# Three weight loads asked for by ScalarE instead of SyncE

### What is the reference?

```python
h = gelu(embedding @ W0 + b0); h = gelu(h @ W1 + b1)
att = softmax(h @ W2 + b2)                      # 128 x 8
agg_w = einsum('bk,koi->boi', att, weight)      # 64 x 64 for each sample
y = einsum('boi,bih->boh', agg_w, x) + (att @ bias_k)[:, :, None]
y = y.reshape(-1, 1024)
probs = softmax(y @ W_router.T); top 2 of 8 experts, weights made to sum to 1
out = y @ W_base.T + b_base + sum over the two experts of weight * (y @ A.T) @ B * 2
return x + out.reshape(x.shape)
```

### What was edited?

The three requests leave SyncE's list and stand at the head of ScalarE's program, ahead of its first wait. Sizes, tiles, semaphores and all that follows a load stay.

```diff
             sp.dma_start(keep_sb[:], keep).then_inc(keep_in, 16)
             sp.dma_start(xT_sb[:, 1:4, :].rearrange("p b n -> p (b n)"), xT_units[0][:, XBLOCK:]
                          ).then_inc(first_xT_in[1], 16)
-            sp.dma_start(w_stage[:, 1, :], wide_blocks[2]).then_inc(b21_in, 16)
             for r in range(GROUPS):
                 rows = slice(r * GROUP_ROWS, r * GROUP_ROWS + KERNELS)
                 sp.dma_start(mix_w_sb[rows, :], mix_w[r * KERNELS:(r + 1) * KERNELS, :]).then_inc(mix_w_in, 16)
-            sp.dma_start(b12_sb[:], wide_blocks[1]).then_inc(b12_in, 16)
-            sp.dma_start(b22_sb[:], wide_blocks[3]).then_inc(b22_in, 16)
...
+            act.dma_start(w_stage[:, 1, :], wide_blocks[2]).then_inc(b21_in, 16)
+            act.dma_start(b12_sb[:], wide_blocks[1]).then_inc(b12_in, 16)
+            act.dma_start(b22_sb[:], wide_blocks[3]).then_inc(b22_in, 16)
             act.wait_ge(first_xT_in[0], 16)
             first_x_high("A11")
```

### Where does the old version spend its time?

One profiled execution on the slowest core, in us unless ns is written; L12 is line 12 of the kernel. 1 busy time (PEld: TensorE's weight loads), 2 busy tenths in 40 slices (PEclk: granted clock), 3 DMA queues, 4 the chain that ended last, 5 costly groups with the idle time before them and its releaser, 6 DMA issues.

```text
span 964.3 us, 18723 instructions
## 1 busy us (share of the span) xinstructions
PE 940.7 (98%) x6705; PEld 935.2 (97%) x6705; DVE 698.6 (72%) x1552; ACT 332.0 (34%) x662; POOL 87.0 (9%) x134
## 2 busy tenths in 40 slices
PE   5998999999999999999999999999999999999997
PEld 5997999999999999999999999999999999999996
DVE  4978777777777687767687767677767677767785
ACT  5543333333323333323333323333323333333331
POOL 0001000001001001101010101010101010100100
PEclk9999999999999999999999999999999999999999
DMA  7415343444343534443434443444434344434334
GB/s 264 175 45 134 113 117 107 124 99 111 111 131 90 133 90 110 114 131 92 129 91 108 119 126 98 124 97 109 123 116 107 114 115 107 111 111 123 99 89 110
DMA packets 34945, 111.33 MB, mean 115 GB/s; under 512 B 13008, under 2 KB 13264, under 8 KB 30448
## 3 DMA queue, kind: packets, MB, share of 16 engines
q1 hardware_dynamic: 25712, 77.55, 22.0%
q0 software_dynamic: 9216, 33.56, 21.0%
HBM read 75.37 MB, written 35.65 MB: 115 GB/s over the span
## 4 chain that ended last, share of the span: by engine, by line
PE 94%; DVE 2%; DMA 1%; ACT 1%; issue 1%; SPq 0%; DVEq 0%
PE ps L400 24%; PE ps L404 24%; PE ps L402 24%; PE ps L457 9%; PE ps L434 3%; PE ps L435 3%; PE ps L436 3%; DMA w_stage<-in_wide 1%; PE ps L470 1%; PE ps L426 0%; PE ps L427 0%; ACT w_hi L661 0%; DVE t_lo L937 0%; PE ps L473 0%; DVE x_sb L930 0%
## 5 line engine op out<-in xcount | busy, mean ns | idle before, releaser
L400 PE MATMUL ps<-w_hi,x_hi 128*128 128x290 f32 x1552 | 464.1, 299 | 12.6 <-DVE w_lo L937 9.8
L402 PE MATMUL ps<-w_lo,x_hi 128*128 128x290 f32 x1552 | 461.1, 297 | 0.0
L404 PE MATMUL ps<-w_hi,x_lo 128*128 128x290 f32 x1552 | 460.2, 297 | 0.0
L400 PEld LDWEIGHTS ps<-w_hi,x_hi 128*128 128x128 f32 x1552 | 294.0, 189 | 14.9 <-issue 10.6
L404 PEld LDWEIGHTS ps<-w_hi,x_lo 128*128 128x128 f32 x1552 | 293.8, 189 | 0.0
L402 PEld LDWEIGHTS ps<-w_lo,x_hi 128*128 128x128 f32 x1552 | 293.7, 189 | 0.0
L623 ACT CAST x_hi<-xT_sb 128x512 fp32r<-128x512 f32 x186 | 115.7, 622 | 194.7 <-DVE xT_sb L856 168.1
L840 DVE TENSOR_TENSOR x_lo<-xT_sb,x_hi 128x512 fp32r<-128x512 f32 x186 | 127.6, 686 | 34.9 <-ACT x_hi L623 34.9
L817 POOL DMA_DIRECT2D x_sb<-in_x x64 | 56.4, 882 | 531.2 <-DVE x_sb L930 531.2
L916 DVE TENSOR_TENSOR hwT_lo<-ps,hwT_hi 128x128 fp32r<-128x128 f32 x64 | 18.7, 292 | 100.9 <-ACT hwT_hi L635 100.0
L638 ACT COPY sum<-ps 128x580 f32<-128x580 f32 x96 | 61.9, 645 | 63.2 <-PE ps L404 62.6
(11 more groups left out here) (96 smaller groups left out, 1097.2 us busy)
## 6 DMA issues: line engine op xcount, KB each, us to landing
x_sb<-in_x POOLq DMA_DIRECT2D x64, 512.0 KB, 5.4
result<-x_sb SPq DMA_DIRECT2D x64, 512.0 KB, 2.8
xT_sb<-in_xT SPq DMA_DIRECT2D x31, 1024.0 KB, 4.8
b_sb<-in_wide SPq DMA_DIRECT2D x2, 1160.0 KB, 13.5
agg_w_rows<-agg_w SPq DMA_DIRECT2D x1, 2048.0 KB, 7.5
mix<-agg_w_rows SPq DMA_DIRECT2D x124, 16.0 KB, 3.9
w_stage<-in_wide SPq DMA_DIRECT2D x2, 580.0 KB, 6.3
w_stage<-in_wide SPq DMA_DIRECT2D x1, 1160.0 KB, 11.9
```

What stands on the lines that cost most here:

```text
L400: nc.tensor.matmul(dst, x_hi[:, s, rows], high[:, c, cols], start=first, stop=False, skip_group_check=True)
L402: nc.tensor.matmul(dst, x_hi[:, s, rows], low[:, c, cols], start=False, stop=False, skip_group_check=True)
L404: mm = nc.tensor.matmul(dst, x_lo[:, s, rows], high[:, c, cols], start=False, stop=last, skip_group_check=True)
```

### How fast was the old version?

| what | value |
|---|---|
| median of 3 runs | 965.82 us (965.64 to 966.46) |
| profiled execution: its own time | 965.93 us |
| profiled execution: span | 964.3 us |
| PE (TensorE matmuls) busy | 940.7 us, 98% |
| DVE (VectorE) busy | 698.6 us, 72% |
| ACT (ScalarE) busy | 332.0 us, 34% |
| PE's share of the chain that ended last | 94% |

### What happened to the run time?

The edit cost 0.62% of the run time.

The changed kernel takes 972.24 us (971.65 to 972.95, six runs) against 966.12 us (965.64 to 967.34, six runs) of the kernel before: a ratio of 1.0062, with a 95% interval of 1.0049 to 1.0075. It is slower by 6.1 us. The profiled execution took 972.16 us, its span is 970.5 us, and the page shows the loss in TensorE's first slice, 3 tenths where 5 stood before; TensorE's work is the same (940.2 us busy against 940.7).

A forecast was written before the change was run, and what follows sets the result against it. TensorE was taken to bound the kernel, gapless from 22 us; x's landing at 15 to 17 us plus 7 us of work, against 20.6, loses 1.4 to 3.4 us before A12. Taking 3 gave 968.8 us, range 966.0 to 972.0.

The forecast's parts named there:

- the upper case: Start of the kernel: the blocks' longer rows get the larger share, so SyncE's first 2.5 MB land near 17 us.
- the sum: Before A12: landing of x's late quarters plus 7 us of work behind it, 22 or 24 us, against 20.6 before.
- the even sharing: Start of the kernel: queues share evenly, so SyncE's first 2.5 MB land after about 4.9 MB moved, near 15 us.

### Why the forecast had the right sign and too small a size

The main cause of the 6.1 us: the three weight blocks, 3.56 MB that nobody needs before other loads have been worked on, now pass ahead of B11's second half and the last three quarters of x's unit 0. These quarters come at 19.4 us instead of 11.2, and all that stands in line behind them comes late; the A12 product, the first that needs B21's split, starts 5.75 us later, and the rest of the kernel follows at about that distance. It is shown by the kernel in which one queue alone asked for everything in the order in which the loads landed after the change: 973.1 us, 7.1 over the kernel before, with A12 6.8 us late and the three quarters at 20.4.

Point by point:

- That only the first 22 us count, and that a delay there reaches the end one for one, was right: in the change and in four more kernels the delay of A12, 1.5 to 6.8 us, agrees with the extra time of the kernel within half a microsecond. The reason given, a TensorE without a gap from 22 us on, was too strong: it is idle for 4.3 us between 62 and 100 us, before and after the change alike, and such gaps merely move with the rest.
- That at most 0.56 us, ScalarE's wait for B21, could be won was not contradicted: the wait is gone in the changed kernel, and B21's cast is later all the same, as it stands behind a cast of x in a fixed order (21.6 us instead of 15.8).
- That the work behind the late quarters of x, two casts, a table load, gelu and VectorE's low part, takes 7 us was right: from 19.38 to the end of the low part at about 26.3.
- The step that failed is the landing of those quarters, forecast near 15 us if the queues share evenly and near 17 if the blocks with the longer rows get more; 19.4 was measured. The direction of the upper case was right, and its landing was 2.4 us too early. B11's second half was forecast for 11 to 15 and came at 16.8. With 19.4 in the sum, 19.4 + 7.0 - 20.6 = 5.8 us, the forecast would have been about 972. The forecast was 968.8, its range ended at 972.0, and 972.24 was measured.
- The sum also left a wait out: gelu waits for TensorE's first condition product, which stands behind B11's first half (1.76 us of waiting before the change). In the changed kernel that product was over at 18.0, and the late x hid it. With B12 and B22 alone moved to ScalarE's queue it ended last: x came at 16.4, for which the sum gives a loss of 2.8 us, and the kernel took 4.0 more.

Two things separate the landing from the forecast. First, the queues did not share by bytes. In the changed kernel the landings alternate, one load of each queue, whatever its size: first x 7.5, B21 8.0, B11's first half 11.6, B12 12.0, the small parameters 14.9, B22 15.5, and only then B11's second half, 16.8. With the three blocks cut into four loads each, of rows a quarter as long, the same bytes let B11's second half through at 12.1, and the kernel took 969.7 us; the rest of x still came at 17.2, later than the 14.4 estimated for turns of single rows, so the exact rule stays open. The Trainium skill, "DMA: Bandwidth & Descriptors", section "Queues, rings and completion order", has each DMA engine take the queues in turn, a packet at a time; the alternating landings agree with that, and how many rows or bytes make up one turn is seen in no run here.

Second, the upper case, in which all passes first, was put near 17 us as if the 6 MB moved at the full rate from early on: at 430 GB/s they take 14 us, which leaves 3 for the start. The slices of the changed kernel run at 98 to 347 GB/s in the first 7 us, so that 6.2 MB had moved only at about 18.5. The second queue hardly fills that room: 0.16 MB more than before in 5.5 us. An estimate made afterwards from the profile before comes closer: there the first 2.5 MB, up to these quarters, had landed at 11.2 us, and 3.56 MB more at 430 GB/s take 8.3 us, which makes 19.5. The same working puts the even sharing, with 4.9 MB moved in all, at 16.8 instead of 15.

The Trainium skill, "DMA: Bandwidth & Descriptors", section "Issuing engines are not separate DMA queues", says that loads asked for by different engines end up on the same 16 DMA engines and interleave, and that only issue time is saved; on the bandwidth the trace agrees, with a peak of 452 GB/s against 449 before.

Of the three blocks B12 and B22 weigh most: with these two alone on ScalarE's queue the kernel took 970.1 us, 4.0 over, though neither was ever waited for; with B21 alone it took 968.1, 2.0 over. The requests on ScalarE cost nothing in the changed kernel: its table load was over at 3.6 us, and the first x came at 7.5.

### What carries over to other kernels?

Here a second queue added no bandwidth to transfers that already ran at their limit (a peak of 452 GB/s against 449); it changed the order in which the bytes came, and loads needed late pushed back loads needed first, though some of these had been asked for at the same time. List the loads by when the work needs them. For the last one that the chain waits for, take its landing in the profile before and add the bytes that may now pass ahead of it, at the full rate; then add the fixed work behind it. In this case such estimates, made after the runs, give 19.5 us for all three blocks (19.4 measured with two queues, 20.4 with one), 16.7 for B12 and B22 alone (16.4), and 14.0 for B21 alone (14.5). Where the other queue holds large loads with long rows, as here, count all their bytes as passing ahead. Then look for the other waits on the same path: with fewer blocks moved it was TensorE, not x, that gelu waited for.

### What did the runs show of the hardware?

- In the changed kernel two queues were served by loads in turn, not by bytes: 0.26 MB of x and 1.19 MB of B21, asked for in the same moment, landed at 7.5 and 8.0 us. With one queue, x at its head and the same B21 behind it, x was there at 5.4.
- The price of a request rose where many were made: three on ScalarE took 0.41 to 0.46 us each, eight in a row behind four others 5.36 us, 0.67 each, which held its table load until 8.5 us.
- In the kernel before, the bandwidth falls to 158 and 175 GB/s between 12.4 and 15.1 us, with the next loads already asked for; a fall of this kind stands in the kernel with the blocks cut into shorter rows too (187) and in that with B21 alone moved (142), and in the changed kernel the rate stays at 393 or more from 8 us until the last slice of the loads. Which transfer causes it was not tried.
